# The prologue of a four-layer convolution and expert network reordered: loads, zero products, tables and splits

**Trace summary.** One profiled execution on the slowest core, in us unless ns is written; L12 is line 12 of the kernel. 1 busy time (PEld: TensorE's weight loads), 2 busy tenths in 40 slices (PEclk: granted clock), 3 DMA queues, 4 the chain that ended last, 5 costly groups with the idle time before them and its releaser, 6 DMA issues.

```text
span 426.6 us, 8833 instructions
## 1 busy us (share of the span) xinstructions
PE 417.0 (98%) x3540; PEld 317.4 (74%) x3540; DVE 268.9 (63%) x582; ACT 123.8 (29%) x298; POOL 76.3 (18%) x67
## 2 busy tenths in 40 slices
PE   7999899999999999999999999999999999999996
PEld 5787577868777888888888888776756567777885
DVE  4895284138118314768755767685869987897871
ACT  1642430112122014214242252220414433355130
POOL 2044420240060024010100101000000143144130
PEclk9799999999999999999999999999999999999999
DMA  8993235023001000002102015058330000002222
GB/s 269 310 384 96 51 78 145 2 61 88 0 0 49 0 2 26 2 1 75 51 26 94 7 51 171 3 174 286 103 100 2 2 0 2 2 16 86 101 98 98
DMA packets 31731, 33.18 MB, mean 78 GB/s; under 512 B 5814, under 2 KB 22582, under 8 KB 31160
## 3 DMA queue, kind: packets, MB, share of 16 engines
q1 hardware_dynamic: 31280, 32.11, 24.1%
q10 hardware_dynamic: 288, 0.57, 0.4%
q0 software_dynamic: 128, 0.00, 0.0%
HBM read 23.76 MB, written 8.91 MB: 77 GB/s over the span
## 4 chain that ended last, share of the span: by engine, by line
PE 92%; DMA 3%; SPq 1%; DVE 1%; ACT 1%; issue 1%; DVEq 0%; ACTq 0%
PE bank L1193 25%; PE bank L1194 23%; PE bank L1195 23%; PE bank L1204 6%; PE bank L1433 3%; DMA setup<-in_setup 2%; PE bank L1575 2%; PE bank L1453 2%; PE bank L1520 1%; DMA xf<-scratch_x 1%; PE bank L1594 1%; PE bank L1462 1%; PE bank L1601 1%; PE bank L1521 1%; PE bank L1463 1%
## 5 line engine op out<-in xcount | busy, mean ns | idle before, releaser
L1193 PE MATMUL bank<-wa_hi,y_hi 128*128 128x512 f32 x192 | 78.3, 408 | 0.0
L1194 PE MATMUL bank<-wa_lo,y_hi 128*128 128x512 f32 x192 | 75.6, 394 | 0.0
L1195 PE MATMUL bank<-wa_hi,y_lo 128*128 128x512 f32 x192 | 75.4, 393 | 0.0
L1193 PEld LDWEIGHTS bank<-wa_hi,y_hi 128*128 128x128 f32 x192 | 36.4, 190 | 13.7 <-issue 5.1
L1195 PEld LDWEIGHTS bank<-wa_hi,y_lo 128*128 128x128 f32 x192 | 36.5, 190 | 7.9
L1194 PEld LDWEIGHTS bank<-wa_lo,y_hi 128*128 128x128 f32 x192 | 36.5, 190 | 7.2 <-issue 0.2
L741 DVE TENSOR_TENSOR x<-bank,x 128x512 f32<-128x512 f32 (+1 forms) x48 | 31.6, 680 | 8.9 <-PE bank L1195 8.8
L632 POOL TENSOR_TENSOR st_lo<-F,st_hi 128x512 fp32r<-128x512 f32 x16 | 20.6, 1292 | 84.4 <-ACT st_hi L415 84.4
L757 DVE TENSOR_TENSOR F<-bank,coef 128x512 f32<-128x512 f32 x16 | 10.9, 691 | 36.8 <-PE bank L1195 36.7
L715 DVE TENSOR_TENSOR F<-bank,ctx_b 128x512 f32<-128x512 f32 x28 | 17.4, 684 | 26.4 <-PE bank L1204 26.4
L534 ACT ACTIVATE F<-bank,bias_t 128x128 f32<-128x128 f32 x80 | 21.6, 393 | 37.3 <-PE bank L1433 35.1
(11 more groups left out here) (200 smaller groups left out, 750.1 us busy)
## 6 DMA issues: line engine op xcount, KB each, us to landing
xf<-in_x SPq DMA_DIRECT2D x16, 256.0 KB, 5.5
x<-in_x SPq DMA_DIRECT2D x4, 1024.0 KB, 17.9
scratch_x<-x SPq DMA_DIRECT2D x16, 256.0 KB, 2.1
xf<-scratch_x SPq DMA_DIRECT2D x16, 256.0 KB, 4.0
out_x<-x SPq DMA_DIRECT2D x16, 256.0 KB, 2.1
x<-in_worg SPq DMA_DIRECT2D x1, 1024.0 KB, 8.2
raw_dn<-in_lora_dn SPq DMA_DIRECT2D x1, 1024.0 KB, 12.5
raw_up<-in_lora_up SPq DMA_DIRECT2D x1, 1024.0 KB, 14.5
```

The costliest lines, as they stand in the source:

```text
L1193: mm(out, lh, rh, start=first, stop=False, skip_group_check=True)
L1194: mm(out, lh, rl, start=False, stop=False, skip_group_check=True)
L1195: return mm(out, ll, rh, start=False, stop=last, skip_group_check=True)
```

**Starting point.**

| what | value |
|---|---|
| median of three runs | 428.62 us |
| the profiled execution's own time, and its span | 428.58 us, 426.6 us |
| TensorE busy (PE) | 417.0 us, 98% of the span |
| VectorE busy (DVE) | 268.9 us, 63% |
| ScalarE busy (ACT) | 123.8 us, 29% |
| GpSimd busy (POOL) | 76.3 us, 18% |
| chain that ended last: PE, DMA, DVE, ACT | 92%, 3%, 1%, 1% of the span |
| convolution of the first group: start, length | 9.22 us, 3.44 us |
| first product with `worg`: start | 19.88 us |
| first product with the up weights: start | 48.66 us |

**Reference program.**

```python
# layer 0, condition: grouped convolution of 9 taps, plus a context per batch
out = conv1d(x, weight, padding=4, groups=4)
out = out + einsum('nd,od->no', c, c_weight)[:, :, None] + bias[None, :, None]
# layer 0, feed-forward: 8 experts of rank 64, softmax over all of them
base = einsum('bsi,oi->bso', y, W_org)
q = einsum('bi,ki->bk', y.mean(axis=1), Wq)
coeffs = softmax(einsum('bk,ek->be', q, lora_keys) / sqrt(K))
h = einsum('bsi,eir->bser', y, lora_down)
x = x + base + einsum('be,bser,ero->bso', coeffs, h, lora_up)   # x is [64, 32, 512]
# layers 1 and 3, condition: attention over 8 kernels, from the same condition vector
h = gelu(gelu(c @ W0 + b0) @ W1 + b1)
att = softmax(h @ W2 + b2)
agg_w = einsum('bk,koi->boi', att, kernels)
# layers 1 and 2 score by low-rank tables: (y @ Wq.T) @ keys.T, (y @ A.T) @ LiMEs.T
```

**Modification.** The first load of `setup` on ScalarE's queue is cut to the condition and the context's weights; the hidden layers' weights and `cst` are loaded behind xhat on SyncE's queue. TensorE runs six zero products ahead of the convolution, the first hidden layer behind it, and five zero products (for two) behind each hidden layer. The attention products stand behind the second quarter of the first pair, the first table behind the first pair, the other two behind the second pair, and they are written to bank 0 instead of bank 7. The splits of the mixed kernels (`kern_lo`) and of the up weights (`up_lo`) go from GpSimd to VectorE. TensorE's wait for the last copies of the aggregated kernels (`agg_sb`) goes from ahead of the up products of the first chunk to behind them. ScalarE's and VectorE's own order follows.

```diff
 WARM_UP = 10
-KEEP_UP = 2
+KEEP_UP = 5
...
-        NAMES = """cst_in setup_in setup2_in kernels_in conv0_in conv2_in org_in dn_in up_in x_in stage_in w2s_in
+        NAMES = """cst_in mw_in setup_in setup2_in kernels_in conv0_in conv2_in org_in dn_in up_in x_in stage_in w2s_in
...
                 sp.dma_start(xf[:, t, :, 1:M + 1], xh_dram[t]).then_inc(s["xf_in"], 16)
+            sp.dma_start(setup[:, S_MW:S_WQ0], t_in["setup"][:, S_MW:S_WQ0]).then_inc(s["mw_in"], 16)
+            sp.dma_start(cst[:, :], t_in["cst"]).then_inc(s["cst_in"], 16)
...
-            act.dma_start(setup[:, 0:S_WQ0], t_in["setup"][:, 0:S_WQ0]).then_inc(s["setup_in"], 16)
-            act.dma_start(cst[:, :], t_in["cst"]).then_inc(s["cst_in"], 16)
+            act.dma_start(setup[:, 0:S_MW], t_in["setup"][:, 0:S_MW]).then_inc(s["setup_in"], 16)
...
             act.wait_ge(s["cst_in"], 16)
-            gelu(0)
...
             raw_hi(0, raw_org, 0)
-            raw_hi(0, raw_org, 1)
-            gelu(1)
-            raw_hi(0, raw_org, 2)
-            raw_hi(0, raw_org, 3)
+            gelu(0)
+            for c in range(1, 4):
+                raw_hi(0, raw_org, c)
...
                 first_y_hi(r, 0)
+            gelu(1)
...
                      accum_out=att_s[:, j:j + 1]).then_inc(s["att_exp"], 1)
-            act.wait_ge(s["tables_ps"], 3)
-            copy(kq0[:, :, :], pb[7][:, 0:R * E0].rearrange("p (r e) -> p r e", r=R), ACT.Copy,
-                 scale=1.0 / (S * float(P) ** 0.5)).then_inc(s["kq0_sb"], 1)
-            slices = setup[:, S_SLICE:S_ALL].rearrange("p (r e) -> p r e", r=R)
-            copy(slices[:, :, ZS:ZS + E2], pb[7][:, R * E0:R * (E0 + E2)].rearrange("p (r e) -> p r e", r=R), ACT.Copy)\
-                .then_inc(s["delta_slice_sb"], 1)
-            act.wait_ge(s["kq1_zero"], 1)
-            copy(KQ1[:, :, 0:E1], pb[7][:, 64:64 + R * E1].rearrange("p (r e) -> p r e", r=R), ACT.Copy).then_inc(s["kq1_hi"], 1)
-            act.wait_ge(s["kernels_in"], 48)
-            for j in range(2):
-                for h in range(2):
-                    copy(kern_r[:, j, h * D:(h + 1) * D], kernels[:, j, h * D:(h + 1) * D], ACT.Copy).then_inc(s["kern_hi"], 1)
...
                 raw_hi(1, raw_dn, c)
+            act.wait_ge(s["tables_ps"], 1)
+            copy(kq0[:, :, :], pb[0][:, 0:R * E0].rearrange("p (r e) -> p r e", r=R), ACT.Copy,
+                 scale=1.0 / (S * float(P) ** 0.5)).then_inc(s["kq0_sb"], 1)
+            act.wait_ge(s["kernels_in"], 48)
+            for j in range(2):
+                for h in range(2):
+                    copy(kern_r[:, j, h * D:(h + 1) * D], kernels[:, j, h * D:(h + 1) * D], ACT.Copy).then_inc(s["kern_hi"], 1)
+            act.wait_ge(s["up_in"], 16)
+            for c in range(4):
+                raw_hi(2, raw_up, c)
+            act.wait_ge(s["tables_ps"], 3)
+            slices = setup[:, S_SLICE:S_ALL].rearrange("p (r e) -> p r e", r=R)
+            copy(slices[:, :, ZS:ZS + E2], pb[0][:, R * E0:R * (E0 + E2)].rearrange("p (r e) -> p r e", r=R), ACT.Copy)\
+                .then_inc(s["delta_slice_sb"], 1)
+            act.wait_ge(s["kq1_zero"], 1)
+            copy(KQ1[:, :, 0:E1], pb[0][:, 64:64 + R * E1].rearrange("p (r e) -> p r e", r=R), ACT.Copy).then_inc(s["kq1_hi"], 1)
...
             exp0_of(0)
-            act.wait_ge(s["up_in"], 16)
-            for c in range(4):
-                raw_hi(2, raw_up, c)
...
-            def up_lo(c):
-                pool.wait_ge(s["raw_hi"], 8 + c + 1)
-                lo(lora_up[1][:, c], raw_up[:, c, :], lora_up[0][:, c]).then_inc(s["up_lo"], 1)
...
-            for j in range(2):
-                for h in range(2):
-                    pool.wait_ge(s["kern_hi"], 2 * j + h + 1)
-                    part = slice(h * D, (h + 1) * D)
-                    lo(kern_r[64:KS, j, part], kernels[64:KS, j, part], kern_r[64:KS, j, part]).then_inc(s["kern_lo"], 1)
-            pool.wait_ge(s["kern_lo"], 4)
-            for c in range(4):
-                up_lo(c)
...
-            def experts0(i):
+            def experts0(i, parts=range(4)):
                 dve.wait_ge(s["coef_sb"], i + 1)
-                for c in range(4):
+                for c in parts:
...
-            def first_y_half(half):
-                for j in range(CG):
-                    first_y(j, half)
-                for j in range(CG):
-                    first_turn(j, half)
-            first_y_half(0)
-            org_lo(0)
-            first_y_lo(0, 0)
+            def up_lo(c):
+                dve.wait_ge(s["raw_hi"], 8 + c + 1)
+                tt(lora_up[1][:, c], raw_up[:, c, :], lora_up[0][:, c].bitcast(F32), ALU.subtract).then_inc(s["up_lo"], 1)
+            def kern_lo(j, h):
+                dve.wait_ge(s["kern_hi"], 2 * j + h + 1)
+                part = slice(h * D, (h + 1) * D)
+                tt(kern_r[64:KS, j, part], kernels[64:KS, j, part], kern_r[64:KS, j, part].bitcast(F32), ALU.subtract)\
+                    .then_inc(s["kern_lo"], 1)
+            for j in range(CG):
+                first_y(j, 0)
+            for j in range(CG):
+                first_turn(j, 0)
+            for r in range(R):
+                org_lo(r)
+                first_y_lo(r, 0)
+            for j in range(CG):
+                first_y(j, 1)
...
                     .then_inc(s["att_max"], 1)
-            for r in range(1, R):
-                org_lo(r)
-                first_y_lo(r, 0)
-            first_y_half(1)
-            dve.wait_ge(s["kq1_hi"], 1)
-            tt(KQ1[:, :, E1:2 * E1], pb[7][:, 64:64 + R * E1].rearrange("p (r e) -> p r e", r=R), KQ1[:, :, 0:E1].bitcast(F32),
-               ALU.subtract).then_inc(s["kq1_lo"], 1)
+            for j in range(CG):
+                first_turn(j, 1)
...
                 sum_rows(r)
-            dve.wait_ge(s["slice_w_hi"], 2)
-            dve.wait_ge(s["sl_zero"], 1)
-            slices_f = setup[:, S_SLICE:S_ALL].rearrange("p (r e) -> p r e", r=R)
-            tt(SL[:, :, Z2:2 * Z2], slices_f[:, :, 0:Z2], SL[:, :, 0:Z2].bitcast(F32), ALU.subtract).then_inc(s["slice_w_lo"], 1)
-            tt(SL[:, :, 2 * Z2:2 * Z2 + 2 * E2], slices_f[:, :, ZS:SLICES], SL[:, :, ZS:SLICES].bitcast(F32),
-               ALU.subtract).then_inc(s["slice_w_lo"], 1)
-            softmax0(0)
...
                    att_r[:, j:j + 1], None, ALU.mult).then_inc(s["att_ready"], 1)
+            for j in range(2):
+                for h in range(2):
+                    kern_lo(j, h)
+            dve.wait_ge(s["kq1_hi"], 1)
+            tt(KQ1[:, :, E1:2 * E1], pb[0][:, 64:64 + R * E1].rearrange("p (r e) -> p r e", r=R), KQ1[:, :, 0:E1].bitcast(F32),
+               ALU.subtract).then_inc(s["kq1_lo"], 1)
+            dve.wait_ge(s["slice_w_hi"], 2)
+            dve.wait_ge(s["sl_zero"], 1)
+            slices_f = setup[:, S_SLICE:S_ALL].rearrange("p (r e) -> p r e", r=R)
+            tt(SL[:, :, Z2:2 * Z2], slices_f[:, :, 0:Z2], SL[:, :, 0:Z2].bitcast(F32), ALU.subtract).then_inc(s["slice_w_lo"], 1)
+            tt(SL[:, :, 2 * Z2:2 * Z2 + 2 * E2], slices_f[:, :, ZS:SLICES], SL[:, :, ZS:SLICES].bitcast(F32),
+               ALU.subtract).then_inc(s["slice_w_lo"], 1)
+            softmax0(0)
+            for c in range(4):
+                up_lo(c)
+            experts0(0, range(2))
...
             tt(attR[32:32 + K1, :, :], attT[32:32 + K1, :, :], attR[32:32 + K1, :, :].bitcast(F32), ALU.subtract).then_inc(s["att_lo"], 1)
-            experts0(0)
+            experts0(0, range(2, 4))
...
-            def up0_and_next(i):
+            def up0_and_next(i, first=False):
...
                 alone(pe)
+                if first:
+                    pe.wait_ge(s["agg_sb"], 4)
...
                     if part == 0:
-                        last = mm(pb[7][:, r * E0:(r + 1) * E0], setup[:, S_WQ0 + r * M:S_WQ0 + (r + 1) * M], cst[:, C_KEYS0:C_KEYS0 + E0],
+                        last = mm(pb[0][:, r * E0:(r + 1) * E0], setup[:, S_WQ0 + r * M:S_WQ0 + (r + 1) * M], cst[:, C_KEYS0:C_KEYS0 + E0],
...
                     elif part == 1:
-                        last = mm(pb[7][:, 32 + r * E2:32 + (r + 1) * E2], setup32[:, T_A2T + r * M:T_A2T + (r + 1) * M],
+                        last = mm(pb[0][:, 32 + r * E2:32 + (r + 1) * E2], setup32[:, T_A2T + r * M:T_A2T + (r + 1) * M],
...
                     else:
-                        last = mm(pb[7][:, 64 + r * E1:64 + (r + 1) * E1], setup32[0:16, T_WQ1 + r * M:T_WQ1 + (r + 1) * M],
+                        last = mm(pb[0][:, 64 + r * E1:64 + (r + 1) * E1], setup32[0:16, T_WQ1 + r * M:T_WQ1 + (r + 1) * M],
...
-            hidden(0)
+            zeros(6)
...
             conv(0, 0)
+            pe.wait_ge(s["mw_in"], 16)
+            hidden(0)
+            zeros(KEEP_UP)
...
-            pe.wait_ge(s["cst_in"], 16)
-            pe.wait_ge(s["hid_sb"], 4)
-            pe.wait_ge(s["ones_set"], 1)
-            for j in range(2):
-                att_ps = pb[6][0:B, 4 * B + j * K1:4 * B + (j + 1) * K1]
```

(34 more changed lines are left out.)

**Forecast.** TensorE was taken to bound the kernel. Gains of 3.9 + 1.8 + 1.2 + 0.9 less costs of 3.2, 0.85 and 0.2 gave about 3.6 us of 428.6: 425.0 us predicted, between 422.0 and 427.8.

**Outcome.** Change in run time: -0.37%.

The changed kernel takes 426.38 us (median of 13 runs, 425.25 to 427.90), the kernel before on the same chip 428.03 us (13 runs, 426.16 to 429.86). The ratio is 0.9963, with a 95% interval from 0.9946 to 0.998: about 1.6 us faster, a small gain but outside the noise. The profiled execution took 426.91 us, its span is 425.1 us.

A forecast was written before the change was run, and what follows sets the result against it.

The forecast's parts named there:

- so a shorter prologue moves everything behind it: Whole kernel: TensorE, busy in 98% of the span, bounds it, so a prologue ending before about 48.7 us moves everything.
- The first product: Prologue: without `setup` and three table products ahead, first-quarter splits done at about 16.0 us instead of 19.9; 3.9 us gained.
- The clock: First products, at granted clock 0.58: zero products save 1.8 us, nine steps of 0.43 us becoming 0.23.
- The tables: Between and behind the pairs: the three tables come back at about 1.06 us each at full clock, costing 3.2 us.
- The attention products between two quarters: First pair in the prologue: attention products added between two quarters cost 0.85 us.
- GpSimd's splits: VectorE's 64x24 multiplication, 2.31 us for two calls: with GpSimd idle, TensorE's 1.2 us wait should go.
- The wait for the aggregate copies: Ahead of the first up products: the 0.9 us wait is put behind useful products and gained.
- The split of the key table: VectorE, with eight added splits, reaches it at 33.9 us; TensorE needs it at 33.7, so 0.2 us is lost.
- The risk that was named: VectorE, with kernel and up splits ahead of scores and experts, delays the softmax; TensorE waits some 5 us, about 430 us.

**Why the prediction was right in its direction and too high in its gain.**

The prediction was 425.0 us, a gain of 3.6 us, within 422.0 to 427.8; measured were 426.38 us, a gain of 1.6 us. The prologue gained what was forecast, and 1.6 us of it were given back one group later.

**Main cause.** In the prologue TensorE kept its full clock: from 20 to 24 us the granted clock is 1.00 where it was 0.58. The second and third of the small table products take 0.98 and 0.94 us instead of 1.69 and 1.80, and the first nine products with `worg` 2.29 us instead of 3.87. That is 3.15 of the 3.6 us by which the products with the experts' up weights start sooner (45.05 us instead of 48.66). Everything else, the load of `setup` and the tables taken out from ahead of the first product, what was put back behind it, and two waits of 0.9 us that are gone, comes to about 0.5 us together.

Of these 3.6 us, 1.6 are lost because ScalarE stands still for the loads of layer 1's weights, which SyncE issues only after the aggregated kernels have been stored. That chain became shorter by only 2.0 us (ScalarE's split of group 1 starts at 57.99 us instead of 60.01), while VectorE hands over group 1 at 56.18 instead of 59.91. With nothing but those loads issued ahead of the store, the kernel took 424.62 us instead of 426.38, and the convolution of group 2 came 1.66 us closer to the one of group 1.

**The step that failed** is "so a shorter prologue moves everything behind it". It was read from TensorE's busy share, 98%, and its share of the chain, 92%. In the kernel before, ScalarE's split of group 1 followed its input by 0.10 us (59.91 to 60.01), and the engine had idled 9.8 us for a load just ahead of it: there was no slack in that chain for a TensorE that comes 3.7 us sooner.

**The first product, right.** Forecast about 16.0 us, measured 16.16; before 19.88. The convolution was to come half a microsecond sooner and came 0.2 (9.00 us instead of 9.22).

**The clock, right in kind, too small in size, and not the zero products' work alone.** The products start 0.23 us apart instead of 0.43. The forecast gave the clock 1.8 us, for nine products; these gained 1.58. But it took the tables out at the times they had at the low clock (4.55 us in all) and put them back at the full clock, so another 1.57 us of the clock's gain stood in its sum as a gain of the order. The total of the prologue came out by luck in this: the order itself brought little.

The runs say that neither part suffices to hold the clock. The new order with the zero products of before took 427.58 us, and its clock held (a mean of 0.999 or more) in 3 of 10 runs; the old order with the new zero products took 428.03 us, and in none of 12 runs did the clock hold all through. Both ratios to before, 0.9989 and 0.9991, have 1 in their intervals; together the two parts give 0.9963. The full clock held in 11 of 13 runs of the changed kernel and in none of 46 of the kernel before.

That the order brings anything at the end besides the clock is not shown. The kernel before, at a mean clock of 0.994 to 0.996, took 426.34 to 427.25 us in 14 runs; the changed kernel, in its two runs at 0.995, took 427.71 and 427.90. The old order with the new zero products took 425.66 and 425.71 us in its two runs at 0.998, the changed kernel 425.25 to 427.16 at 0.999 or more. These are few runs, and where in the span an unprofiled run lost its clock is not on record.

That TensorE's clock has two levels, 1.2 and 2.4 GHz, and that a throttled state is the default which activity releases, is stated by the Trainium skill (TensorE: Matmul & The Clock Gate, section What's actually happening). The trace shows both levels within one prologue, granted as 0.50 and 1.00. It also shows TensorE losing its clock while it is busy: in the old order with more zeros it was busy from 14 to 24 us without a gap, and the clock fell to 0.50 at 18 us, after some 3 us of attention and table products.

**The tables, mis-sized.** Their return was priced at 3.2 us; they cost 0.79, 0.98 and 0.94 us, 2.7 together. The attention products between two quarters cost 0.84 us (19.14 to 19.98 us), as forecast (0.85).

**GpSimd's splits, a gain that came from elsewhere.** Forecast were 1.2 us because the small attention multiplication would no longer run beside GpSimd; TensorE's wait for it was 0.9 us in the kernel before, and it is gone. The multiplication did fall, from 2.31 us in the chain to 0.36 us. But with the splits back on GpSimd it takes 2.43 us again and the kernel 426.07 us, no slower: there the multiplication is done at 31.5 us and used some 6 us later, without a wait. Moving it forward removed the wait; moving the splits was not needed for it. That this term came true was luck. The Trainium skill (SBUF — State Buffer, section Who interferes with whom) says that VectorE and GpSimd share a port pair, and that a scalar multiplication can be among the VectorE instructions that want it; the trace agrees, 2.43 us beside GpSimd and 0.36 us without.

**The wait for the aggregate copies, worth nothing at the end.** Forecast were 0.9 us for putting it behind useful products. With the wait put back the up products start at 45.90 us instead of 45.05 and the kernel took 426.22 us, no slower. The copies themselves come no earlier, and ScalarE's next work hangs on them by the store and the loads. What the moved wait is worth once the loads go ahead of the store was not tried.

**The split of the key table, mis-sized but harmless.** VectorE was to reach it at 33.9 us and to hold TensorE by 0.2; it was done with it at 32.2 us and TensorE came to the scores at 34.1.

**The risk that was named, not met.** VectorE's added splits were to delay the softmax by some 5 us in the bad case; no wait of TensorE for the softmax is in the profile.

**Open.** What the old order would take with the clock held from end to end was not measured, nor what decides in which runs the clock falls. 0.6 us more are missing at the last convolution of layer 2, whose load took 4.75 us for 4.13. In the other profiles it took 4.08 us (old order) and 4.15 to 4.77 us (four of the new order); whether that is chance or a consequence of the new order was not tried.

**What to carry to other kernels.**

When a change brings one engine ahead, look for the next place where it meets another engine that is on time by a hair: a wait that does not show before (0.10 us here) takes 1.6 of 3.6 us after. Loads that need only a free buffer should be issued ahead of a store that waits for a result: behind it in SyncE's program they waited with it, and moving them was worth 1.76 us here. And before a part of a change is credited, it should be undone alone: here two of the parts were worth nothing alone, and two others brought a measurable gain only together. A run's time should also be set beside its clock before its order is credited.

**What the runs showed of the hardware that was not expected.**

The clock of TensorE fell to half in the midst of work, not behind idle time: in the old order with more zero products, at 18 us, between the second and the third table, after TensorE had been busy 2.00 of 2.00 us from 14 us on. In a run of the new order with few zero products it was busy only 2.17 of the 4 us from 12 to 16 us, and the clock stayed at 1.00. And with one and the same program it falls in some runs and not in others: that kernel took 425.83 to 426.53 us in the three runs with a mean clock of 0.999 or more and 428.05 to 428.90 us in the four with 0.992 or less: ten runs of one program spread over 3 us.
